# A macaron transformer layer on one NeuronCore: down projections in two parts, and a hand-written order of steps rearranged

## Chip, cores and metric

The kernel runs on one core of a Trainium2 chip. Its time is the device time of that core in microseconds (us). The kernel before takes 1202.03 us, the median of 3 runs (1201.96 to 1202.49).

## What is computed

The layer is FFN, attention, FFN, each on the layer-normed x and each added back to x. x has 16 sequences of 512 rows and 128 columns, in fp32; there are 16 heads of 8 columns, the FFN's hidden size is 384, and its weights wg, wu and wd are int32 times 1/127.

```python
def _L0_attn_ref(x, qkv_w, qkv_b, proj_w, proj_b):
    B, L, C = x.shape
    H, D = (NUM_HEADS, HEAD_DIM)
    scale = D ** (-0.5)
    qkv = x @ qkv_w.T + qkv_b
    qkv = qkv.reshape(B, L, 3, H, D).transpose(2, 0, 3, 1, 4)
    q, k, v = (qkv[0], qkv[1], qkv[2])
    cos, sin = rope_cos_sin(L, D)
    q = apply_rotary(q, cos, sin)
    k = apply_rotary(k, cos, sin)
    attn = jnp.einsum('bhqd,bhkd->bhqk', q, k) * scale
    attn = jax.nn.softmax(attn, axis=-1)
    out = jnp.einsum('bhqk,bhkd->bhqd', attn, v)
    out = out.transpose(0, 2, 1, 3).reshape(B, L, C)
    return out @ proj_w.T + proj_b

def _L0_ffn_ref(x, w_gate, w_up, w_down):
    gate = jnp.einsum('bsd,hd->bsh', x, wg)
    up = jnp.einsum('bsd,hd->bsh', x, wu)
    h = jax.nn.silu(gate) * up
    return jnp.einsum('bsh,dh->bsd', h, wd)

x = x + 0.5 * _L0_ffn_ref(_layernorm(x, axis=-1), w_gate, w_up, w_down)
x = x + _L0_attn_ref(_layernorm(x, axis=-1), qkv_w, qkv_b, proj_w, proj_b)
x = x + 0.5 * _L0_ffn_ref(_layernorm(x, axis=-1), w_gate, w_up, w_down)
```

## The kernel before

A batch is one sequence: four row tiles of 128. Attention has 16 heads in 4 groups of 4 and, for each head, 4 tiles of 128 keys, so 64 tiles (head, key tile) a batch. Each tile is computed twice. The `max` pass (L625) computes scores with queries on the partitions into one of three PSUM banks, and DVE reduces each to the negated maximum (L500). The `exp` pass (L613) computes the scores with keys on the partitions, the maximum already subtracted by an extra row of the operands, into one of two banks; ACT takes the exponential (L441), and PE multiplies four of these tiles by v into `pv_ps` (`pv`, L641). The operands of both passes sit on strips of 32 partitions, one a head, so up to four of these matmuls can run side by side.

**The order is written out by hand.** A batch has 32 steps. Step s of batch b holds exp tiles 2s and 2s+1 of this batch, and the max tiles 42 further on: exp, max, exp, max. The table `WHEN` (L40) gives every other piece of work an offset in steps against step 0 of its own batch: ("xT1", 0, -75) of batch 9 stands in step 32 x 9 - 75, which is step 21 of batch 6. An offset with .5 puts the work between the two exps of the step after. `plan` (L66) makes one list of this, PLAN, and each engine walks the same list and issues its own part of each piece, in this order and no other. So a piece that waits holds up all that is behind it on its engine. Work of five batches is in the list side by side: while batch 6 does its exps, FFN2 of batch 5 ends, FFN1 and qkv of batch 8 run, and batch 9 and 10 begin.

Pieces, in the order a batch meets them (n is 1, 2 or 3 for the three norms):

- `load` (SP): x of the batch into `x_in`. `statsn` in two halves and `aggrn` (DVE L549, L556; POOL L354): mean, variance, 1/std. `normn` (POOL L365): `x_hat`.
- `xTn` (PE L597): four transpositions of x_hat into a dense bank; ACT copies them out (L447, L450). `split1`, `split3` (POOL L344, L346): the copy is split into a high and a low part.
- `gate`, `up` in three parts j (PE L661, three matmuls each), `silu` in three parts (ACT tanh L474, then DVE L530), `hid` (DVE L537): silu times up.
- `down` in four parts, one a row tile (PE L668), `ffn1`, `ffn2` (DVE L563, L577): the add to x. `res` (POOL L380): x plus the bias of the projection.
- `qkv` in four parts (PE L675, ACT copy L459), `rope` in four parts (POOL), `kT`, `qT` (PE L597), `kSplit`, `qSplit` (POOL), `place` (SP, 28 transfers into the strips), `vAug` (POOL L414).
- `neg`, `maxT`, `rows`: the maxima of 8 heads, transposed (PE L631), copied (ACT L463), put into the operands by SP. exps of tiles 32 on wait for the second of these.
- `oCopy` (ACT L468), `oT` (PE), `oDiv` (DVE L518, L523), twice a batch: PV's result copied, transposed, divided. `attnT`, `proj` (PE), `attnAdd` (DVE L571). `store` (SP L311).

**The two dense banks.** All pieces on PE other than max, exp and pv write to `dense_ps`, two PSUM banks taken in turn in the order of PLAN (`number_uses`, L91). The k-th use has bank k modulo 2, and PE waits before it until use k - 2 has been read (L605). For a gate the reader is silu, for an up hid, for a transposition ACT's copy, for down the add. In the kernel before all four downs are one use, in one bank, read by one add of 512 columns. In what follows [0] and [1] name the bank as batch 6 has it; a batch has 29 uses (31 after the change), so the two swap from one batch to the next.

In batch 6 the steps 20 to 22 read, on PE behind each step's exp, max, exp, max: gate2.2 [0], pv.9 | up2.2 [1], xT1 [0] | pv.10, oT.0 [1]. Step 9 has nothing on PE behind its exps and maxes, and steps 13 and 15 have qkv.2, qkv.3 and xT3. The line that sorts the pieces within a batch, so that pv comes ahead and oCopy, oT and oDiv behind:

```python
for what, x, when in sorted(WHEN, key=lambda e: (e[0] != "pv", e[0] in ("oCopy", "oT", "oDiv"))):
    at.setdefault(STEPS * b + when, []).append((what, b, x))
```

Pieces of an earlier batch come ahead of those of a later one in the same step, whatever they are.

Of the kernel before, what the change touches and what calls it, by code (L numbers as in the profile page):

```python
# [47 lines left out]
    ("xT2", 0, -54), ("qkv", 0, -53), ("qkv", 1, -53), ("qkv", 2, -51), ("qkv", 3, -51),  # L48
# [17 lines left out]
def plan():  # L66

    at = {}
    for b in range(B):
        for what, x, when in sorted(WHEN, key=lambda e: (e[0] != "pv", e[0] in ("oCopy", "oT", "oDiv"))):  # L70
            at.setdefault(STEPS * b + when, []).append((what, b, x))
    out = []
    for step in range(math.floor(min(at)), math.ceil(max(at)) + 1):
        for n in (2 * step, 2 * step + 1):
            if n % 2:
                out += at.get(step - 0.5, [])
            if 0 <= n < B * TILES:
                out.append(("exp", *divmod(n, TILES)))
            if 0 <= n + LEAD < B * TILES:
                out.append(("max", *divmod(n + LEAD, TILES)))  # L80
        out += at.get(step, [])
    return out
# [8 lines left out]
def number_uses():  # L91


    use, done, gate, stat = {}, {}, {}, {}
    for st in PLAN:
        what, b, x = st
        if what in DENSE_USERS and not (what.startswith("down") and x):
            use[st] = len(use)
        if what in DENSE_USERS and not (what.startswith("down") and x < T - 1):
            done[(what, b, 0) if what.startswith("down") else st] = len(done)  # L100
        if what.startswith("gate"):
            gate[st] = len(gate)
        if what.startswith("aggr"):
            stat[st] = len(stat)
    return use, done, gate, stat


def macaron_layer(nc, x, qkv_w, qkv_b, proj_w, proj_b, w_gate, w_up, w_down, rope_cos, rope_sin, out):
    USE, DONE, GATE, STAT = number_uses()
    GATES = list(GATE)  # L110
    with ExitStack() as ctx:  # L111
# [136 lines left out]

        def flat(t):
            return t[:].rearrange("p t c -> p (t c)")  # L250
# [13 lines left out]
        def _(sp):  # L264
# [22 lines left out]
            def run(st):  # L287
# [21 lines left out]
                elif what == "store":  # L309
                    wait_read(sp, ("down2", b, 0))  # L310
                    sp.dma_start(out_d[b], y_out[:]).then_inc(stored, 16)  # L311
# [167 lines left out]
        def _(dve):  # L479
# [13 lines left out]
            def run(st):  # L493
# [45 lines left out]
                elif what.startswith("stats"):  # L539
                    n = int(what[-1]) - 1  # L540
                    src = (x_in[b % 2], x_ffn1, x_attn)[n]
                    if not x:
# [3 lines left out]
                        else:  # L546
                            wait_read(dve, ((("down1", b, 0)), ("proj", b, 0))[n - 1])
# [10 lines left out]
                elif what == "ffn1":  # L558
                    st = ("down1", b, 0)
# [3 lines left out]
                    nc.vector.tensor_tensor(flat(x_ffn1), dense_ps[k][:], flat(x_in[b % 2]), ALU.add).then_inc(dense_read[k], 1)  # L563
                elif what == "attnAdd":
# [3 lines left out]
                    if b >= 1:  # L568
                        wait_read(dve, ("down2", b - 1, 0))
                    dve.wait_ge(res_ready, b + 1)  # L570
                    nc.vector.tensor_tensor(flat(x_attn), dense_ps[k][:], flat(x_res[b % N_RES]), ALU.add).then_inc(dense_read[k], 1)  # L571
                elif what == "ffn2":
                    st = ("down2", b, 0)
# [3 lines left out]
                    nc.vector.tensor_tensor(flat(y_out), dense_ps[k][:], flat(x_attn), ALU.add).then_inc(dense_read[k], 1)  # L577
# [4 lines left out]
        def _(pe):  # L582
# [17 lines left out]
            def run(st):  # L600
# [62 lines left out]
                elif what.startswith("down"):  # L663
                    k = bank((what, b, 0))
# [5 lines left out]
                    if x == T - 1:  # L670
                        ins.then_inc(dense_ready, 1)
# [48 lines left out]
```

## Time and profile before

| | |
|---|---|
| median of the timed runs | 1202.03 us |
| time of the profiled execution | 1211.47 us |
| its span, first to last instruction | 1209.6 us |
| PE busy (matmul) | 1044.6 us, 86%, 6349 instructions |
| PE weight loads, beside it | 491.3 us, 41% |
| DVE busy | 879.3 us, 73%, 1812 instructions |
| ACT busy | 719.5 us, 59% |
| POOL busy | 549.9 us, 45% |
| the DVE max reductions (L500), 1024 of them | 666.5 us |
| the exps on ACT (L441), 1024 | 557.1 us |
| mean granted clock of TensorE | 0.936 |

Busy time is the union of the recorded instructions of an engine. A matmul record starts when it is issued and its end is modelled, and the next one starts before that end, so PE busy doesn't mean PE at its peak. In a timeline row the first number is the start in us from the start of the span, the second the duration; what stands in brackets at the end is how long the engine was idle before, and who released it. The execution has three stages: some 120 us until the first exp, 16 batches of exps one behind the other, and about 37 us behind the last exp, in which the last FFN2 runs alone. A batch in the middle is 66.46 us long; times such as 555.72 in the rows lie in batch 6, whose step 0 starts at 516.06.

### The profile page before, as it was taken

Reading aid. Unit: us, or ns where it says so; the run is one execution under the profiler, and the core shown is the slowest. Engines: PE = TensorE matmul, PEld = TensorE weight load, DVE = VectorE, ACT = ScalarE, POOL = GpSimd, SP = SyncE. Lnnn points to the kernel's source line nnn. Section 1 sums busy time; section 2 is a strip of 40 time slices with the busy share of each in tenths; the row PEclk is TensorE's granted clock in tenths of the full one; section 3 lists DMA queues with packets and bytes.
Section 4 is the critical chain, followed back from the end, with each engine's and each line's share of the span. In section 5 each row is a group of like instructions: output and inputs, shape, how many; then the busy total and the mean of one; then the engine's idle time right before and its main releaser. Section 6 shows DMA issues by size and latency. Waiting matters only on the chain. (4 is left out here: it accounts for less than half of the span.)

```text
span 1209.6 us, 18358 instructions
## 1 busy us (share of the span) xinstructions
PE 1044.6 (86%) x6349; PEld 491.3 (41%) x6349; DVE 879.3 (73%) x1812; ACT 719.5 (59%) x1351; POOL 549.9 (45%) x599
## 2 busy tenths in 40 slices
PE   3368989898989999898989999898989899888984
PEld 2234434444434344444434344444444343333333
DVE  2138788787878888887878788787878787688412
ACT  1111677666676767676666667576666667576650
POOL 5756254734463644536353635547354617120202
PEclk8676999999999999999999899999999999799786
DMA  1020102020201102020202011020202010110000
GB/s 55 13 64 17 50 3 64 10 56 11 59 17 41 35 24 52 11 62 13 56 11 54 23 30 45 11 65 10 56 11 65 3 48 19 35 31 11 2 9 9
DMA packets 27323, 38.12 MB, mean 32 GB/s; under 512 B 8096, under 2 KB 9760, under 8 KB 27232
## 3 DMA queue, kind: packets, MB, share of 16 engines
q1 hardware_dynamic: 27232, 36.96, 11.7%
q8 instruction: 51, 0.84, 0.3%
q14 instruction: 40, 0.33, 0.1%
HBM read 5.34 MB, written 4.19 MB: 8 GB/s over the span
## 5 line engine op out<-in xcount | busy, mean ns | idle before, releaser
L500 DVE TENSOR_REDUCE neg_max<-max_ps 128x1 f32<-128x512 f32 x1024 | 666.5, 685 | 202.4 <-PE max_ps L625 199.1
L441 ACT ACTIVATE probs<-exp_ps 128x512 f32<-128x512 f32 x1024 | 557.1, 598 | 217.2 <-PE exp_ps L613 215.3
L613 PE MATMUL exp_ps<-q_op,k_op 32*128 32x512 f32 x1024 | 319.2, 508 | 21.6 <-ACT probs L441 21.4
L625 PE MATMUL max_ps<-k_op,q_op 32*128 32x512 f32 x1024 | 329.7, 511 | 3.5 <-DVE neg_max L500 2.8
L641 PE MATMUL pv_ps<-probs,v_aug 128*32 128x512 f32 x2048 | 282.3, 624 | 1.2 <-ACT probs L441 1.2
L613 PEld LDWEIGHTS exp_ps<-q_op,k_op 32*128 32x128 f32 x1024 | 126.4, 186 | 277.9 <-ACT probs L441 190.0
L625 PEld LDWEIGHTS max_ps<-k_op,q_op 32*128 32x128 f32 x1024 | 130.6, 187 | 24.6 <-DVE neg_max L500 20.7
L354 POOL TENSOR_SCALAR var_eps<-mean_var 128x4 f32<-128x4 f32 x48 | 11.2, 234 | 274.8 <-DVE mean_var L556 274.6
L530 DVE SCALAR_TENSOR_TENSOR silu<-tanh,dense_ps 128x512 f32<-128x512 f32 x96 | 65.2, 679 | 61.2 <-ACT tanh L474 61.2
L668 PE MATMUL dense_ps<-w_downT,hid 128*128 128x128 f32 x768 | 102.8, 285 | 6.1 <-DVE hid L537 4.5
L668 PEld LDWEIGHTS dense_ps<-w_downT,hid 128*128 128x128 f32 x768 | 91.5, 193 | 22.3 <-issue 16.6
L474 ACT ACTIVATE tanh<-dense_ps 128x512 f32<-128x512 f32 x96 | 57.7, 601 | 70.3 <-PE dense_ps L661 68.5
L414 POOL TENSOR_TENSOR v_aug<-qkv,b_qkv 128x128 f32<-128x128 f32 x64 | 27.2, 456 | 117.9 <-PE pv_ps L641 117.9
L597 PE MATMUL dense_ps<-ident,x_hat 128*128 128x128 f32 x192 | 35.2, 311 | 39.4 <-POOL x_hat L365 26.3
L641 PEld LDWEIGHTS pv_ps<-probs,v_aug 128*32 128x32 f32 x2048 | 40.7, 109 | 66.3 <-issue 59.8
L537 DVE TENSOR_TENSOR hid<-silu,dense_ps 128x512 f32<-128x512 f32 x96 | 65.3, 680 | 2.2 <-PE dense_ps L661 1.0
L675 PE MATMUL dense_ps<-w_qkvT,xT 128*128 128x384 f32 x128 | 55.9, 566 | 4.0 <-ACT xT L450 3.8
L661 PE MATMUL dense_ps<-3_hi,w_gate_hi 128*128 128x512 f32 x48 | 24.5, 510 | 32.4 <-DVE silu L530 20.5
L365 POOL TENSOR_SCALAR x_hat<-x_in,mean_var,rstd 128x128 f32<-128x128 f32 x64 | 50.3, 798 | 3.2 <-issue 3.0
L365 POOL TENSOR_SCALAR x_hat<-x_ffn,mean_var,rstd 128x128 f32<-128x128 f32 x64 | 50.2, 798 | 3.2 <-issue 3.0
L365 POOL TENSOR_SCALAR x_hat<-x_attn,mean_var,rstd 128x128 f32<-128x128 f32 x64 | 50.2, 798 | 3.2 <-issue 3.0
L344 POOL CAST 3_hi<-3_whole 128x512 fp32r<-128x512 f32 x16 | 9.8, 611 | 91.7 <-ACT 3_whole L447 91.7
(99 smaller groups left out, 1172.9 us busy)
## 6 DMA issues: line engine op xcount, KB each, us to landing
q_op<-q_hi SPq DMA_DIRECT2D x128, 64.0 KB
k_op<-k_hi SPq DMA_DIRECT2D x128, 64.0 KB
x_in<-L_attn_x SPq DMA_DIRECT2D x16, 256.0 KB, 2.7
q_op<-q_lo SPq DMA_DIRECT2D x64, 64.0 KB
k_op<-k_lo SPq DMA_DIRECT2D x64, 64.0 KB
out<-y_out SPq DMA_DIRECT2D x16, 256.0 KB, 2.0
q_op<-zeros SPq DMA_DIRECT2D x64, 16.0 KB
q_op<-max_rows SPq DMA_DIRECT2D x64, 16.0 KB
```

Source lines behind the costliest of these rows:

```text
L365: ins = nc.gpsimd.tensor_scalar(x_hat[n][:, t, :], src[:, t, :], mean_var[n][:, t, 0:1], rstd[n][:, t:t + 1], ALU.subtract, ALU.mult)
L441: nc.scalar.activation(probs[:, t, hs, :], exp_ps[n % N_EXP][:], ACT.Exp).then_inc(exp_done, 1)
L474: nc.scalar.activation(tanh[:, x, :], dense_ps[bank(st)][:], ACT.Tanh, scale=0.5).then_inc(tanh_ready, 1)
L500: nc.vector.tensor_reduce(neg_max[x // PAIR_TILES][:, t, 4 * half + hs:4 * half + hs + 1], max_ps[m % N_MAX][:], AX_X, ALU.max, negate=Tru ...
L530: nc.vector.scalar_tensor_tensor(silu[n % 2][:], tanh[:, x, :], 1.0, dense_ps[k][:], ALU.add, ALU.mult).then_inc(dense_read[k], 1)
L537: nc.vector.tensor_tensor(hid[:, x, :], silu[n % 2][:], dense_ps[k][:], ALU.mult).then_inc(dense_read[k], 1)
L597: ins = nc.tensor.transpose(dense_ps[k][:, tile(t)], src(t), ident[:])
L613: nc.tensor.matmul(exp_ps[n % N_EXP][:], operand["k"][b % 2][head_strip(hs), g, tile(t)], operand["q"][b % 2][head_strip(hs), g, :], start ...
L625: nc.tensor.matmul(max_ps[m % N_MAX][:], operand["q"][b % 2][head_strip(hs), g, tile(t)], operand["k"][b % 2][head_strip(hs), g, :], start ...
L641: ins = nc.tensor.matmul(pv_ps[head_strip(hs), :], v_aug[b % 2][:, t, g, hs, :], probs[:, t, hs, :], start=(x % 8 == 0), stop=(x % 8 == 7))
L668: ins = nc.tensor.matmul(dense_ps[k][:, tile(x)], hid[:, j, tile(x)], w_downT[:, j, :], start=(j == 0), stop=(j == J - 1))
L675: nc.tensor.matmul(dense_ps[k][:, 0:3 * C], xT_2[:, tile(x)], w_qkvT[:], start=True, stop=True).then_inc(dense_ready, 1)
```

## The change

The table of offsets is edited, down's four parts become two uses of a bank each, each with its own add of 256 columns, and the sort is made over all batches of a step, so that pv is first in a step whatever batch it belongs to.

In steps of a batch's exps, modulo 32, on the engines where they stand:

| piece | step before | step after |
|---|---|---|
| xT1, split1 | 21 | 9 |
| xT3, split3 | 15 | 13 |
| qkv.3 | 13 | 15 |
| load | 18 | 10 |
| stats1.0, stats1.1 | 23, 24 | 13, 14 |
| aggr1 | 25 | 15 |
| norm1 | 25 | 23 |
| norm3, stats3.1 | 10, 9 | 9, 8.5 |
| first add of FFN1, second | one add, 3.5 | 1.5, 3.5 |
| stats2.0, stats2.1, aggr2 | 4, 4.5, 5 | 3, 4, 4.5 |
| first add of FFN2, second | one add, 25.5 | 23.5, 25.5 |
| pv against oT.1 in step 2, gate2.2 in step 20 | behind | ahead |

The banks, in use order: down.0 and down.1 are [0], the piece between (oT.1 or kT) [1], down.2 and down.3 [0] again, so that these wait for the first add. attnAdd and the store now wait for both adds of FFN2, stats2.1 for the second of FFN1.

```diff
-    ("load", 0, -110), ("stats1", 0, -105), ("stats1", 1, -104), ("aggr1", 0, -103), ("norm1", 0, -103),
-    ("xT1", 0, -75), ("split1", 0, -75),
+    ("load", 0, -118), ("stats1", 0, -115), ("stats1", 1, -114), ("aggr1", 0, -113), ("norm1", 0, -105),
+    ("xT1", 0, -87), ("split1", 0, -87),
...
-    ("down1", 0, -63), ("down1", 1, -63), ("down1", 2, -61), ("down1", 3, -61), ("ffn1", 0, -60.5),
-    ("stats2", 0, -60), ("stats2", 1, -59.5), ("aggr2", 0, -59), ("norm2", 0, -59), ("res", 0, -58),
-    ("xT2", 0, -54), ("qkv", 0, -53), ("qkv", 1, -53), ("qkv", 2, -51), ("qkv", 3, -51),
+    ("down1", 0, -63), ("down1", 1, -63), ("ffn1", 0, -62.5), ("down1", 2, -61), ("down1", 3, -61), ("ffn1", 1, -60.5),
+    ("stats2", 0, -61), ("stats2", 1, -60), ("aggr2", 0, -59.5), ("norm2", 0, -59), ("res", 0, -58),
+    ("xT2", 0, -54), ("qkv", 0, -53), ("qkv", 1, -53), ("qkv", 2, -51), ("qkv", 3, -49),
...
-    ("stats3", 0, 40), ("stats3", 1, 41), ("aggr3", 0, 41), ("norm3", 0, 42),
-    ("xT3", 0, 47), ("split3", 0, 47),
+    ("stats3", 0, 40), ("stats3", 1, 40.5), ("aggr3", 0, 41), ("norm3", 0, 41),
+    ("xT3", 0, 45), ("split3", 0, 45),
...
-    ("down2", 0, 55), ("down2", 1, 55), ("down2", 2, 57), ("down2", 3, 57), ("ffn2", 0, 57.5), ("store", 0, 58),
+    ("down2", 0, 55), ("down2", 1, 55), ("ffn2", 0, 55.5), ("down2", 2, 57), ("down2", 3, 57), ("ffn2", 1, 57.5), ("store", 0, 58),
...
-        for what, x, when in sorted(WHEN, key=lambda e: (e[0] != "pv", e[0] in ("oCopy", "oT", "oDiv"))):
+        for what, x, when in WHEN:
             at.setdefault(STEPS * b + when, []).append((what, b, x))
+    for steps in at.values():
+        steps.sort(key=lambda st: (st[0] != "pv", st[0] in ("oCopy", "oT", "oDiv")))
...
-        if what in DENSE_USERS and not (what.startswith("down") and x):
+        if what in DENSE_USERS and not (what.startswith("down") and x % 2):
             use[st] = len(use)
-        if what in DENSE_USERS and not (what.startswith("down") and x < T - 1):
-            done[(what, b, 0) if what.startswith("down") else st] = len(done)
+        if what in DENSE_USERS and not (what.startswith("down") and x % 2 == 0):
+            done[(what, b, x - 1) if what.startswith("down") else st] = len(done)
...
                 elif what == "store":
                     wait_read(sp, ("down2", b, 0))
+                    wait_read(sp, ("down2", b, 2))
...
+                    elif n == 1:
+                        wait_read(dve, ("down1", b, 2))
...
                 elif what == "ffn1":
-                    st = ("down1", b, 0)
+                    st = ("down1", b, 2 * x)
...
-                    nc.vector.tensor_tensor(flat(x_ffn1), dense_ps[k][:], flat(x_in[b % 2]), ALU.add).then_inc(dense_read[k], 1)
+                    nc.vector.tensor_tensor(halves(x_ffn1, x), dense_ps[k][:, half_cols(x)], halves(x_in[b % 2], x),
+                                            ALU.add).then_inc(dense_read[k], 1)
...
                         wait_read(dve, ("down2", b - 1, 0))
+                        wait_read(dve, ("down2", b - 1, 2))
...
                 elif what.startswith("down"):
-                    k = bank((what, b, 0))
+                    k = bank((what, b, x // 2 * 2))
...
-                    if x == T - 1:
+                    if x % 2:
                         ins.then_inc(dense_ready, 1)
```

ffn2 is changed as ffn1 is.

## Rows read from the trace of the kernel before

**Rows 1.** First line of the page: span and instructions

```profile
span 1209.6 us, 18358 instructions
```

**Rows 2.** Busy time by stretch: us, PE, PEld, DVE, ACT, POOL, clock, DMA

```profile
516.06:582.52 66.46, 60.74 (x397) 28.64 (x397) 54.66 (x114) 44.57 (x85) 33.64 (x36) 1.00 0.13 35
524.02:536.37 12.35, 11.96 (x78) 5.01 (x77) 11.89 (x34) 7.99 (x15) 5.92 (x9) 1.00 0.30 74
650.26:719.46 69.20, 63.75 (x399) 29.64 (x398) 54.74 (x114) 44.68 (x85) 33.64 (x36) 0.95 0.13 34
```

**Rows 3.** Timeline of PE in batch 6, steps 20 to 23: start us, us, what

```profile
555.72 0.49 PE L661 MATMUL dense_ps<-3_hi,w_gate_hi 128*128 128x512 f32 x1 [1.39 <-DVE silu L530]
...
556.61 1.07 PE L641 MATMUL pv_ps<-probs,v_aug 128*32 128x512 f32 x8
557.61 0.49 PE L613 MATMUL exp_ps<-q_op,k_op 32*128 32x512 f32 x1
...
560.11 0.66 PE L597 MATMUL dense_ps<-ident,x_hat 128*128 128x128 f32 x4 [1.10 <-DVE silu L530]
560.69 0.50 PE L613 MATMUL exp_ps<-q_op,k_op 32*128 32x512 f32 x1
...
562.61 0.66 PE L597 MATMUL dense_ps<-ident,oT 128*128 128x128 f32 x4 [0.41 <-DVE hid L537]
563.19 0.49 PE L613 MATMUL exp_ps<-q_op,k_op 32*128 32x512 f32 x1
```

**Rows 4.** Timeline of DVE in the same stretch

```profile
558.17 1.29 DVE L500 TENSOR_REDUCE neg_max<-max_ps 128x1 f32<-128x512 f32 x2 [1.31 <-PE max_ps L625]
...
561.26 0.69 DVE L500 TENSOR_REDUCE neg_max<-max_ps 128x1 f32<-128x512 f32 x1 [1.21 <-PE max_ps L625]
```

**Rows 5.** Timeline of PE in batch 13, steps 21 to 23

```profile
1026.96 0.49 PE L613 MATMUL exp_ps<-q_op,k_op 32*128 32x512 f32 x1
...
1028.30 0.49 PE L613 MATMUL exp_ps<-q_op,k_op 32*128 32x512 f32 x1
...
1030.63 0.50 PE L613 MATMUL exp_ps<-q_op,k_op 32*128 32x512 f32 x1
```

**Rows 6.** Timeline of PE in batch 6, steps 10, 13, 17 and 26

```profile
533.48 0.49 PE L613 MATMUL exp_ps<-q_op,k_op 32*128 32x512 f32 x1 [0.39 <-ACT probs L441]
...
541.07 1.56 PE L675 MATMUL dense_ps<-w_qkvT,xT 128*128 128x384 f32 x4
...
548.27 0.47 PE L661 MATMUL dense_ps<-3_hi,w_gate_hi 128*128 128x512 f32 x1 [0.65 <-POOL 3_lo L346]
...
571.06 0.66 PE L597 MATMUL dense_ps<-ident,rot_a 128*128 128x128 f32 x4 [0.41 <-DVE y_out L577]
```

**Rows 7.** Timeline of POOL in batch 6: norm3, split3

```profile
537.56 3.14 POOL L365 TENSOR_SCALAR x_hat<-x_attn,mean_var,rstd 128x128 f32<-128x128 f32 x4 [0.20 <-issue]
546.15 0.61 POOL L344 CAST 3_hi<-3_whole 128x512 fp32r<-128x512 f32 x1 [5.45 <-ACT 3_whole L447]
```

**Rows 8.** Groups by line, DVE: busy us, mean ns, idle before

```profile
L523 DVE TENSOR_TENSOR attn<-dense_ps,recip 128x128 f32<-128x128 f32 x64 | 15.6, 286 | 1.1
...
L563 DVE TENSOR_TENSOR x_ffn<-dense_ps,x_in 128x512 f32<-128x512 f32 x16 | 10.9, 683 | 6.2 <-PE dense_ps L668 6.2
```

**Rows 9.** Timeline of DVE in batch 6, steps 3, 8 and 12

```profile
522.61 0.69 DVE L500 TENSOR_REDUCE neg_max<-max_ps 128x1 f32<-128x512 f32 x1 [0.73 <-PE max_ps L625]
...
531.43 0.69 DVE L500 TENSOR_REDUCE neg_max<-max_ps 128x1 f32<-128x512 f32 x1 [0.33 <-PE max_ps L625]
...
541.19 1.29 DVE L500 TENSOR_REDUCE neg_max<-max_ps 128x1 f32<-128x512 f32 x2 [0.67 <-PE max_ps L625]
```

**Rows 10.** Timeline of SP in batch 6: the last place transfer issued

```profile
533.34 0.59 SPq L267 DMA_DIRECT2D q_op<-zeros  x1
```

**Rows 11.** The page's part 6: issues, KB each, us to landing

```profile
x_in<-L_attn_x SPq DMA_DIRECT2D x16, 256.0 KB, 2.7
```

**Rows 12.** Timeline of PE at the end: the last down

```profile
1203.54 2.92 PE L668 MATMUL dense_ps<-w_downT,hid 128*128 128x128 f32 x24 [1.51 <-DVE hid L537]
```

More of the change, by code:

```diff
@@ L247, in tile, with half_cols, halves @@
             return slice(t * P, (t + 1) * P)
+        def half_cols(x):
+            return slice(2 * P * x, 2 * P * (x + 1))
+        def halves(t, x):
+            return t[:, 2 * x:2 * x + 2, :].rearrange("p t c -> p (t c)")
         def flat(t):
@@ L546, in run @@
                         else:
-                            wait_read(dve, ((("down1", b, 0)), ("proj", b, 0))[n - 1])
+                            wait_read(dve, (("down1", b, 0), ("proj", b, 0))[n - 1])
+                    elif n == 1:
+                        wait_read(dve, ("down1", b, 2))
                     for t in (2 * x, 2 * x + 1):
@@ L572, in run @@
                 elif what == "ffn2":
-                    st = ("down2", b, 0)
+                    st = ("down2", b, 2 * x)
                     k = bank(st)
@@ L576, in run @@
                     wait(dve, stored, 16 * b)
-                    nc.vector.tensor_tensor(flat(y_out), dense_ps[k][:], flat(x_attn), ALU.add).then_inc(dense_read[k], 1)
+                    nc.vector.tensor_tensor(halves(y_out, x), dense_ps[k][:, half_cols(x)], halves(x_attn, x),
+                                            ALU.add).then_inc(dense_read[k], 1)
             program(run, setup, ("xT1", 0, 0))
```

## The prediction

> **What bounds the kernel now.** I read the page first: in its span of 1209.6 us [rows 1] neither TensorE (PE) nor VectorE (DVE) is full, so the question is who waits for whom. The busy table by batch [rows 2] gives the unit: a batch in the middle takes 66.46 us, PE's records cover 60.74 us of it and DVE's 54.66. Batches 1 to 12 all hold the same work and are 66.4 to 66.7 us long, but for three in which the granted clock fell to the lower level (1.2 of 2.4 GHz) for a while: the row of 69.20 us at a mean clock of 0.95 is one, another is as long, and the third is longer by 1.3 us. Twelve such batches are two thirds of the span, so what is lost in one of them counts twelve times.
>
> Then I read one batch in order of time, PE beside DVE. Within a step PE issues exp, max, exp, max (four matmuls on four row strips, about 0.43 us together), then what the plan puts behind them: a PV (1.00 us, from 556.61 to 557.61), a transposition (0.58 us, from 560.11 to 560.69), a gate or up alone (0.89 us), two downs (about 1.5 us). Adding these for 32 steps gives some 55 us, so PE stands or is held back for some 11 us of each batch, in small pieces. The largest lie together in steps 20 to 22 [rows 3]: gate2.2 comes 1.39 us late, for the silu that frees its bank; xT1 comes 1.10 us late, for the next silu; oT comes 0.41 us late, for hid2.2. DVE isn't full there either: it idles 1.31 and 1.21 us before a max, waiting for PE [rows 4]. So in this stretch PE and DVE wait for each other in turn, through the two dense banks, and the order on PE is what bounds. Elsewhere it is otherwise: from step 4 to step 10 (524.02 to 536.37) DVE is busy 11.89 of 12.35 us [rows 2], and PE waits for it.
>
> **Part 1, xT1 out of step 21 into step 9.** Removed in step 21: a transposition of 0.58 us and its wait of 1.10 us, both on PE's path. Batch 13 of the same trace has no xT1 left to do, and shows the stretch without it: step 21 takes 1.34 us (1026.96 to 1028.30) and step 22 2.33 us [rows 5], where batch 6 takes 3.09 (557.61 to 560.70) and 2.50. Together 1.92 us less; I take 1.8, since there the DVE was a little more behind. Added in step 9: the same 0.58 us. PE idles 0.39 us before the exp of step 10 [rows 6], whose bank ACT is still reading, and right behind it the max waits another 0.2 us or so for DVE. With xT1 between, the exp comes 0.1 us later and the max and PV no later. Cost 0 to 0.2 us; I take 0. If that cover were gone it would be 0.58. Its copy on ACT pushes the exps of step 10 back by half a microsecond, but the PV there needs only those of step 9. Its split on POOL now stands ahead of split3, but behind norm3, where POOL idles 5.45 us [rows 7]; a split takes at most 2.1 (from 546.15 to gate2.0's start at 548.27).
>
> **Part 2, xT3 from step 15 to 13, qkv.3 from 13 to 15.** gate2.0 in step 17 comes 0.65 us late, for split3 on POOL [rows 6]. norm3 ends at 537.56 + 3.14 = 540.70 [rows 7]; PE comes to xT3 in step 13 where qkv.2 now starts, at 541.07 [rows 6], so it is ready, with 0.4 us to spare. split1 is through by 542.8, split3 by 544.9, 2.7 us before gate2.0 wants them. That ends the 0.65 us. Steps 13 to 17 also even out: a transposition in place of a qkv lets step 14's exps start when ACT is ready. Worked through for each step, 0.7 us. rope.0 needs qkv.3, now 2 us later, but POOL only came to rope.0 behind split3, which is now earlier, so rope ends no later, and kT has some 5 us to spare.
>
> **Part 3, PV first.** On PE this changes two steps of a batch: in step 2 PV stands ahead of oT (same sum, nothing waits), and in step 20 ahead of gate2.2. There PV's 1.00 us fits into the 1.39 us wait: gain 1.0, 0.4 stays.
>
> **Part 4, down in two parts.** DVE adds twice 256 columns in place of 512. No row has this size. The add of 512 takes 0.683 us, a PSUM operation of 128 columns 0.286 [rows 8]; between them, 256 columns take 0.418. So a pair costs 0.836, or 0.153 more than one, twice a batch: 0.31 us of DVE. Bounds: 0.57 (two of 128) to 1.37 for a pair. Against it, the first part moves to where DVE idles. In step 2 it is hidden (DVE idles 0.73 us before the max of step 3), so the full stretch behind it loses 0.683 - 0.418 = 0.26 us and takes 0.2 back on PE at proj, behind which DVE idles 0.33 us [rows 9]. In FFN2, the wait of qT for ffn2 in step 26, 0.41 us [rows 6], ends, since the bank ahead of it is kT's; gate1.0 wants ffn2.1 half a step later and finds it done. Gain 0.48 with what hangs on it. The new wait of down.2 for ffn.0 has 0.7 us in hand. The Trainium skill (VectorE: DVE Perf Modes, Rules for kernel authors) advises keeping the number of DVE operations small; by that page's table of costs (The TRN2 errata; 120 cycles and one for each column, at 0.96 GHz) a pair would be an estimated 0.78 us, 0.12 more than one. The durations in the rows agree with a fixed part of about 0.15 us.
>
> **Part 5, stats1, aggr1 and load earlier.** 1.3 us of DVE work leave steps 23 to 25 and go to 13 to 15, where DVE has idle pieces like the 0.67 us at 541.19 [rows 9]; no path gains or loses. stats1 now stands in DVE's queue at about 542.2, ahead of every max, and needs the load. SP issues that behind the last of the place transfers (533.34 + 0.59) [rows 10], and a load lands 2.7 us later [rows 11]: 536.7, 5.5 us early. rows.1, behind the load on SP, is wanted only after the copy of maxT.1, in step 12.
>
> **The sum.** A batch: 1.8 + 0.7 + 1.0 + 0.2 + 0.5 = 4.2 us, to 62.3 us. Twelve: 50.4. Batches 13 and 14, without xT1 to move, keep parts 2 to 4: 2.4 and 2.0. Batch 0 has no FFN2: 0.8. The end: its last down takes 2.92 us and an add follows [rows 12]; in halves 0.27 us less, and batch 14's FFN2 gives 1.7: 2.0. The start: xT1 of batch 2 leaves the path (up to twice 0.58 us, as the clock is mostly low there) and the halves of down1 shorten batch 1's chain by 0.7; 1.9. All together 59.5 us. The profiled execution spans 1209.6 us and its time is 1211.47; less 59.5 it would be 1152.0. The median of the timed runs is 1202.03, 9.4 lower, about what the clock's three falls in the middle (1.3, 2.7 and 2.7 us) and a little more make. I take the same 59.5 from it: 1142.5, and say 1143.
>
> **Rivals.** (a) *The waits come back one place on.* If norm3 isn't through when xT3 is wanted (only 0.4 us are in hand, and PE comes sooner), PE stands at xT3, and what part 2 brings is gone; if tanh and silu of gate2.2 also come late, as ACT and DVE are behind, part 3 goes too. Then a batch gains 2.5, the whole about 37: 1165. For it: thin slack. Against: aggr3 comes earlier too, as stats3.1 moves half a step forward. (b) *The clock.* After the stretch where PE waits for DVE, the granted clock fell in three of the twelve batches, 1.3 to 2.7 us each [rows 2]. xT1 makes this stretch denser. If timed runs had such falls and lose them, another 6.7 us go: 1136. The Trainium skill (TensorE: Matmul & The Clock Gate, A second HAM failure mode: psum-queue depth-cycling) says that small idle pieces between groups of matmuls make the clock swing; by that rule this rival would be right. The other way, a fall of 2.7 us in each of the twelve takes 32 us back: 1175. (c) *Slower: DVE is the bound.* If what PE gives up in waits DVE takes as its own, all that stays of the change is 0.31 us more of DVE in each batch: 16 x 0.31 = 5 us, 1207. This decides only if DVE has no idleness between steps 17 and 27; [rows 4] show 2.5 us in two rows. With operations at the upper bound of a pair (1.37) it would be 16 x 2 x 0.69 = 22 us. (d) *Step 9 isn't empty.* xT1 costs its 0.58 there: twelve times 7 us less gain, 1150.
>
> **Chances.** Forecast with (d): 0.74. (a): 0.11. (b): 0.07 for 1136, 0.04 for 1175. (c): 0.04. The range takes in the forecast, (b)'s 1136 and (d), and goes part of the way to (a): 1134 to 1162. Faster by over 0.2% (about what a measurement of this kernel can tell from no change) 0.95, within 0.2% 0.02, slower 0.03.
>
> **What would show it.** A middle batch of 62.3 us. xT1 between the max of step 9 and the exp of step 10, with DVE's order there as dense as now. Step 21 at 1.3 to 1.4 us. gate2.2 late by 0.4 to 0.5 us, behind a PV. gate2.0 and qT with no wait. The half add at 0.42 us. I am wrong if PE's wait for x_hat or for x_in appears, if a batch is above 64 us, or if the clock falls in most batches.

## The result, and the profile after

The changed kernel takes 1142.61 us (median of 4 runs, 1140.18 to 1145.27), the kernel before beside it 1202.26 us (4 runs, 1201.96 to 1204.22). The ratio is 0.950, with an interval of 0.948 to 0.953. The gain is 59.65 us, where 59.5 was forecast. The total is right to 0.15 us. That it is so close is luck: the table below has misses of both signs, the largest at the start.

The page of the profiled execution, whose own time is 1145.27 us:

```profile
span 1143.7 us, 18451 instructions
PE 1027.2 (90%) x6349; PEld 487.5 (43%) x6349; DVE 878.8 (77%) x1844; ACT 713.7 (62%) x1351; POOL 549.7 (48%) x599
PEclk8765899999999999999999999999999999999776
```

The span is 65.9 us shorter than that of [rows 1], and PE's records cover 90% of it. DVE has 32 instructions more and no more busy time. The clock row is at full speed from the sixth of the 40 slices to the last three: no fall is left in the middle, where the row of 69.20 us in [rows 2] had one. Busy time by stage, kernel after (columns: stretch, its length, then PE, weight loads, DVE, ACT and POOL with their instructions, mean clock, DMA share, GB/s); the rows are the time to the first exp, batches 0, 6, 13 and 14, and batch 15 with what lies behind it:

```profile
0.00:123.61 123.61, 68.72 (x213) 40.75 (x213) 48.23 (x116) 18.19 (x34) 76.39 (x93) 0.71 0.15 37
123.61:183.17 59.56, 52.98 (x327) 22.47 (x327) 48.32 (x96) 40.73 (x78) 25.65 (x24) 0.95 0.11 26
494.34:556.55 62.21, 60.36 (x397) 28.58 (x397) 54.45 (x116) 44.20 (x85) 33.68 (x36) 1.00 0.14 37
930.17:989.62 59.45, 55.82 (x376) 25.48 (x375) 51.03 (x104) 42.25 (x81) 27.47 (x28) 1.00 0.13 34
989.62:1046.00 56.38, 50.91 (x330) 21.41 (x331) 48.00 (x92) 38.94 (x74) 7.96 (x12) 1.00 0.14 36
1046.00:1143.66 97.66, 74.06 (x354) 34.34 (x354) 30.60 (x68) 42.90 (x79) 12.53 (x16) 0.75 0.02 6
```

And the kernel before, the time to the first exp, batch 13, and batch 15 with the end:

```profile
0.00:120.64 120.64, 66.27 (x213) 39.32 (x213) 47.24 (x114) 18.23 (x34) 76.67 (x93) 0.73 0.14 37
985.39:1049.85 64.46, 59.02 (x375) 26.25 (x375) 51.02 (x102) 42.63 (x81) 27.46 (x28) 0.94 0.12 32
1111.48:1209.60 98.12, 74.11 (x354) 34.21 (x354) 30.38 (x66) 43.04 (x79) 12.57 (x16) 0.75 0.02 6
```

| stage | before | after | difference | forecast |
|---|---|---|---|---|
| start, to the first exp | 120.64 | 123.61 | +2.97 | -1.9 |
| batch 0 | 60.13 | 59.56 | -0.57 | -0.8 |
| batches 1 to 12 | 804.62 | 747.00 | -57.62 | -50.4 |
| batch 13 | 64.46 | 59.45 | -5.01 | -2.4 |
| batch 14 | 61.63 | 56.38 | -5.25 | -2.0 |
| batch 15 and the end | 98.12 | 97.66 | -0.46 | -2.0 |
| span | 1209.6 | 1143.7 | -65.9 | -59.5 |

A middle batch takes 62.21 to 62.27 us (one of the twelve 62.43), against 66.46: 4.23 us less, twelve times 50.8. The other 6.8 us in that row are the three falls of the clock, which the changed kernel hasn't. Batches 13 and 14 of before also ran at a mean clock of 0.94 and 0.93. These are spans of the two profiled executions; a timed run has no trace, and of the 59.65 us between the medians only the sum is known.

**The middle batch, in order of time.** The stretch of [rows 3] after the change, PE at the end of step 19, in step 20 and in step 22 (its last row is an oT):

```profile
531.60 1.07 PE L655 MATMUL pv_ps<-probs,v_aug 128*32 128x512 f32 x8
533.06 0.49 PE L675 MATMUL dense_ps<-3_hi,w_gate_hi 128*128 128x512 f32 x1 [0.40 <-DVE silu L539]
...
533.96 0.49 PE L627 MATMUL exp_ps<-q_op,k_op 32*128 32x512 f32 x1
...
537.11 0.66 PE L611 MATMUL dense_ps<-ident,oT 128*128 128x128 f32 x4
```

PV stands ahead of gate2.2, whose wait of 1.39 us is down to 0.40. Step 21 lasts 1.32 us (533.96 to 535.28, before 3.09), and oT has no wait. Step 9 with xT1 in it:

```profile
511.05 0.66 PE L611 MATMUL dense_ps<-ident,x_hat 128*128 128x128 f32 x4
511.63 0.50 PE L627 MATMUL exp_ps<-q_op,k_op 32*128 32x512 f32 x1
511.64 0.50 PE L639 MATMUL max_ps<-k_op,q_op 32*128 32x512 f32 x1
```

Step 9 lasts 1.20 us (510.43 to 511.63), before 1.17 (532.31 to 533.48): the 0.58 us of xT1 fill what was idle. POOL, answering to [rows 7]:

```profile
515.34 3.13 POOL L374 TENSOR_SCALAR x_hat<-x_attn,mean_var,rstd 128x128 f32<-128x128 f32 x4 [0.20 <-issue]
...
521.50 1.27 POOL L355 TENSOR_TENSOR 3_lo<-3_whole,3_hi 128x512 fp32r<-128x512 f32 x1
```

norm3 ends at 518.47, xT3 starts on PE at 519.08: 0.6 us in hand, no wait. split3 is through at 522.77, 2.8 us before gate2.0 (525.58). What is left of PE's waits in this batch, in the view of waits (us in total, times, the longest):

```profile
PE dense_ps L675 <- DVE silu L539: 0.8, 2, 0.4
PE dense_ps L645 <- DVE silu L539: 0.4, 1, 0.4
PE dense_ps L689 <- ACT xT L459: 0.3, 1, 0.3
PE dense_ps L675 <- DVE hid L546: 0.2, 1, 0.2
```

The half adds of FFN1, in the groups by line with shapes kept apart (busy, mean ns of one, idle before); those of FFN2 take the same 416 ns:

```profile
L574 DVE TENSOR_TENSOR x_ffn<-dense_ps,x_in 128x256 f32<-128x256 f32 x32 | 13.3, 416 | 5.6 <-PE dense_ps L682 5.6
```

416 ns, where 418 was read off between two rows. A pair is 0.832 us, so above the estimate of 0.78 from the table of the Trainium skill (VectorE: DVE Perf Modes, The TRN2 errata); the measurement decides.

### The profile page after: what moved, and what is told of

Its sections match the earlier page's. It is cut to its first block and busy times, and to the rows that moved or that the text cites. A ratio compares the mean times of both kernels' runs of the same rounds, so it can differ in the third digit from the quotient of the medians.

```text
span 1143.7 us, 18451 instructions
## 1 busy us (share of the span) xinstructions
PE 1027.2 (90%) x6349; PEld 487.5 (43%) x6349; DVE 878.8 (77%) x1844; ACT 713.7 (62%) x1351; POOL 549.7 (48%) x599
## 5 line engine op out<-in xcount | busy, mean ns | idle before, releaser
L639 PE MATMUL max_ps<-k_op,q_op 32*128 32x512 f32 x1024 | 326.1, 507 | 3.5 <-DVE neg_max L509 3.1
L655 PE MATMUL pv_ps<-probs,v_aug 128*32 128x512 f32 x2048 | 277.1, 613 | 1.2 <-ACT probs L450 1.2
L682 PEld LDWEIGHTS dense_ps<-w_downT,hid 128*128 128x128 f32 x768 | 92.8, 196 | 22.7 <-issue 18.9
L365 POOL TENSOR_TENSOR rstd<-var_eps,minus_half 128x4 f32<-128x4 f32 x48 | 49.6, 1033 | 4.0
L407 POOL TENSOR_TENSOR rot_b<-qkv,sin_t 128x512 f32<-128x512 f32 x32 | 47.7, 1514 | 0.0
```

The costliest lines, as they stand in the source:

```text
L365: nc.gpsimd.tensor_tensor(rstd[n][:], var_eps[n][:], minus_half[:], ALU.pow).then_inc(rstd_ready[n], 1)
L639: nc.tensor.matmul(max_ps[m % N_MAX][:], operand["q"][b % 2][head_strip(hs), g, tile(t)], operand["k"][b % 2][head_strip(hs), g, :], start ...
L655: ins = nc.tensor.matmul(pv_ps[head_strip(hs), :], v_aug[b % 2][:, t, g, hs, :], probs[:, t, hs, :], start=(x % 8 == 0), stop=(x % 8 == 7))
L682: ins = nc.tensor.matmul(dense_ps[k][:, tile(x)], hid[:, j, tile(x)], w_downT[:, j, :], start=(j == 0), stop=(j == J - 1))
```

## The experiments

All are variants of the changed kernel but two, which change one thing in the kernel before. "Middle batch" is the length of one batch in the middle of the profiled execution. The kernel before ran on the same chip beside each group, with medians of 1202.87 to 1205.25 us; every ratio below is to those runs.

**Each part undone.** If the parts of the sum are right and independent, undoing one gives back its term.

xT1 back in step 21:

```diff
-    ("xT1", 0, -87), ("split1", 0, -87),
+    ("xT1", 0, -75), ("split1", 0, -75),
```

> The changed kernel with the first x-hat transposition and its split back in step 21 (everything else as changed). My theory, that PE's order in steps 20 to 22 is what bounds there: xT1 waits again for silu2.2 and costs its own 0.58 us on the path, so a middle batch grows by about 1.8 us, from 62.2 to 64.0, and the kernel by 12 x 1.8 = 21 us or so. Step 9 gets shorter by nothing, as PE waits there for ACT and DVE anyway. Rival (step 9 isn't empty, or DVE is the bound in steps 20 to 22): a batch grows by 1.2 us or less, under 15 us in all. Clock: if this transposition is what keeps the clock up in the stretch behind step 9, one or more middle batches show a mean granted clock under 1.00 again.

Measured: 1163.02 us, 0.967 [0.966, 0.969]; middle batch 64.06. All twelve middle batches of the profiled execution keep the full clock, so it doesn't hang on the place of this transposition alone.

xT3 and qkv.3 back:

```diff
-    ("xT2", 0, -54), ("qkv", 0, -53), ("qkv", 1, -53), ("qkv", 2, -51), ("qkv", 3, -49),
+    ("xT2", 0, -54), ("qkv", 0, -53), ("qkv", 1, -53), ("qkv", 2, -51), ("qkv", 3, -51),
...
-    ("xT3", 0, 45), ("split3", 0, 45),
+    ("xT3", 0, 47), ("split3", 0, 47),
```

> The changed kernel with xT3 and split3 back in step 15 and qkv.3 back in step 13. Theory: gate2.0 waits for split3 again, about 0.65 us, and a middle batch grows by 0.7 us to 62.9; in all 14 x 0.7 = 10 us more, less what the start wins back, as rope of batch 1 gets its qkv.3 earlier (up to 2 us). Rival: POOL's queue now has split1 ahead and rope waits behind aggr1, so nothing but the place of the wait changes, and a batch stays within 0.3 us of 62.2.

Measured: 1154.96 us, 0.960 [0.958, 0.962]; middle batch 62.91. The wait of gate2.0 for split3 is back, in the view of waits:

```profile
PE dense_ps L675 <- POOL 3_lo L355: 0.6, 1, 0.6
```

The start was not shorter but longer, 125.94 us: the first sign that its cause wasn't what I thought.

The sort by batch back:

```diff
-        for what, x, when in WHEN:
+        for what, x, when in sorted(WHEN, key=lambda e: (e[0] != "pv", e[0] in ("oCopy", "oT", "oDiv"))):
...
-    for steps in at.values():
-        steps.sort(key=lambda st: (st[0] != "pv", st[0] in ("oCopy", "oT", "oDiv")))
```

> The changed kernel with the sort made within each batch again, so that PV comes behind gate2.2 in step 20 (and behind oT in step 2). Theory: gate2.2 waits 1.4 us instead of 0.4 and PV's 1.00 us comes behind it: a middle batch grows by 1.0 us to 63.2, the kernel by 15 x 1.0 = 15 us. Rival: the silu of part 2 was waited for in turn, so PV's place only moves the wait: under 0.4 us a batch.

Measured: 1160.15 us, 0.965 [0.963, 0.966]; middle batch 63.17. The wait that PV covered is back in full, on PE:

```profile
538.38 0.50 PE L673 MATMUL dense_ps<-3_hi,w_gate_hi 128*128 128x512 f32 x1 [1.40 <-DVE silu L537]
```

Down in one part, with one bank and one add, the rest as changed (the down, ffn, stats2 and aggr2 lines of the table and the bank bookkeeping as in the kernel before):

```diff
-    ("down2", 0, 55), ("down2", 1, 55), ("ffn2", 0, 55.5), ("down2", 2, 57), ("down2", 3, 57), ("ffn2", 1, 57.5), ("store", 0, 58),
+    ("down2", 0, 55), ("down2", 1, 55), ("down2", 2, 57), ("down2", 3, 57), ("ffn2", 0, 57.5), ("store", 0, 58),
...
-        if what in DENSE_USERS and not (what.startswith("down") and x % 2):
+        if what in DENSE_USERS and not (what.startswith("down") and x):
```

> The kernel before with every edit of the order (xT1, xT3, qkv.3, load, stats1, aggr1, norm1, stats3.1, norm3, PV first), but down in one bank with one add of 512 columns, and stats2 and aggr2 where they were. Theory: qT waits for ffn2 again (0.4 to 0.5 us) and steps 4 to 8 take the whole add of 512 (0.2 us): a middle batch grows by 0.7 us to 62.9, the kernel by about 10 us, and the last FFN2 by 0.27 us. DVE's busy time falls by 16 x 0.31 = 5 us. Rival, that DVE's time is what counts: the kernel gets faster by up to 5 us.

Measured: 1151.01 us, 0.957 [0.955, 0.958]; middle batch 63.00. It is slower by 0.77 us a batch, with 0.16 us less of DVE time: batch 6 has 54.29, against the 54.45 of the kernel after.

```profile
498.36:561.36 63.00, 60.78 (x399) 28.63 (x398) 54.29 (x114) 44.20 (x85) 33.72 (x36) 1.00 0.14 36
```

So the sum of DVE's work isn't what bounds the batch, and rival (c) falls. DVE's busy time over the whole span is 875.2 us, 3.6 less than the 878.8 of the kernel after, where 5 was expected. The batch is longer in two places. Steps 4 to 10 take 12.36 us against 12.09, since proj (step 7) starts 13.73 us into the batch in place of 13.46; and step 26 takes 2.50 us against 2.02, since qT waits for the whole add of FFN2 again. The rows are proj here, proj in the kernel after (its batch 6 begins at 494.34), and the wait of qT:

```profile
512.09 1.16 PE L685 MATMUL dense_ps<-w_projT,attnT 128*128 128x128 f32 x8
```

```profile
507.80 1.16 PE L697 MATMUL dense_ps<-w_projT,attnT 128*128 128x128 f32 x8
```

```profile
PE dense_ps L599 <- DVE y_out L579: 0.4, 1, 0.4
```

load, stats1, aggr1, norm1 back:

```diff
-    ("load", 0, -118), ("stats1", 0, -115), ("stats1", 1, -114), ("aggr1", 0, -113), ("norm1", 0, -105),
+    ("load", 0, -110), ("stats1", 0, -105), ("stats1", 1, -104), ("aggr1", 0, -103), ("norm1", 0, -103),
```

> The changed kernel with load, stats1, aggr1 and norm1 back in steps 18, 23, 24 and 25. Theory: these 1.3 us of DVE's work lie beside idle pieces in either place, and down.2 still finds ffn2.0 done with 0.4 us or so in hand, so a middle batch stays at 62.2 (within 0.15). At the start aggr1 of batch 3 no longer stands ahead of rope of batch 1 on POOL, so the first exp comes up to 1.5 us earlier. Rival: the freed 1.3 us on DVE in steps 23 to 25 are a part of the gain: a batch grows by 0.5 to 1.3 us, the kernel by 6 to 15.

Measured: 1141.05 us (1133.25 to 1144.01), 0.945 [0.941, 0.950]; middle batch 62.23. Part 5 is worth nothing in a batch, as forecast. The first exp comes at 122.21 us, 1.40 earlier than in the kernel after, where up to 1.5 was expected.

**Two parts alone, on the kernel before.** The same table line of xT1 (21 to 9), and the new sort, each by itself:

> The kernel before with xT1 and split1 in step 9, and nothing else. Theory: steps 21 and 22 lose 1.9 us, as batch 13 of the kernel before shows, and step 9 costs nothing: a middle batch takes 64.6 in place of 66.46; the kernel 12 x 1.85 = 22 us less, and up to 7 us less where no middle batch has the clock fall. Rival: without the rest, PE only comes to the wait of the next silu or hid sooner, and a batch gains under 1 us.

Measured: 1179.69 us, 0.981 [0.977, 0.984]; middle batch 64.57.

> The kernel before with the sort over all batches (PV first in every step), and nothing else. Theory: PV's 1.00 us goes into the 1.39 us wait of gate2.2: a middle batch takes 65.5, the kernel 15 us less. xT1 then follows gate2.2 by the same distance and waits the same 1.1 us. Rival: the wait of xT1 for silu2.2 grows by what gate2.2 gains, and a batch gains under 0.4 us. Clock: falls in middle batches, if they come from the stretch of steps 6 to 10, which is as before here, remain in some batches.

Measured: 1185.06 us, 0.984 [0.979, 0.989]; middle batch 65.50.

What each part is worth in a middle batch:

| part | forecast | undone | alone on before |
|---|---|---|---|
| xT1, 21 to 9 | 1.8 | 64.06 - 62.23 = 1.83 | 66.46 - 64.57 = 1.89 |
| xT3 and qkv.3 | 0.7 | 62.91 - 62.23 = 0.68 | |
| PV first | 1.0 | 63.17 - 62.23 = 0.94 | 66.46 - 65.50 = 0.96 |
| down in halves | 0.7 | 63.00 - 62.23 = 0.77 | |
| stats1, load | 0 | 0.00 | |
| sum | 4.2 | 4.22 | |

The parts add up to the whole (66.46 - 62.23 = 4.23), within 0.01 us: none leans on another.

**The start.** After the change it takes 2.97 us more. POOL between 93.96 and 105.33, kernel after:

```profile
93.96 0.23 POOL L363 TENSOR_SCALAR var_eps<-mean_var 128x4 f32<-128x4 f32 x1 [9.75 <-DVE mean_var L567]
94.27 1.03 POOL L365 TENSOR_TENSOR rstd<-var_eps,minus_half 128x4 f32<-128x4 f32 x1
95.28 2.34 POOL L399 TENSOR_TENSOR qkv<-qkv,b_qkv 128x1024 f32<-128x1024 f32 x1
...
103.01 2.34 POOL L413 TENSOR_TENSOR rot_a<-rot_a,rot_b 128x1024 f32<-128x1024 f32 x1
```

And PE there:

```profile
105.50 1.09 PE L611 MATMUL dense_ps<-ident,rot_a 128*128 128x128 f32 x4 [1.12 <-POOL rot_a L413]
```

Rope of batch 1 starts at 95.28; in the kernel before, at 89.32. Two things stand ahead of it: its input comes later, as qkv.3 is two steps later, and aggr1 of batch 3, moved ahead by the change, waits 9.75 us on POOL for a sum of DVE. Then kT waits 1.12 us for rope. In the middle neither costs anything. The experiment takes both away, for the start alone:

```diff
+            if b == 1 and (what, x) == ("qkv", 3):
+                when = -51
+            if b == 3 and what in ("stats1", "aggr1"):
+                when += 8
```

> The changed kernel with two exceptions at the start alone: qkv.3 of batch 1 is back beside qkv.2, and stats1 and aggr1 of batch 3 come 8 steps later, so that rope of batch 1 waits for neither. In the changed kernel the first exp comes at 123.6 us, 3.0 us later than before, where I had forecast 1.9 us earlier. Theory A: late rope is the cause of most of it (kT of batch 1 waits 1.1 us for rope, DVE then idles 2.0 us): rope starts some 4 us earlier, kT doesn't wait, first exp at about 121.5. Theory B: the low clock, which in the changed kernel holds without a break from 78.5 to 112.6 us, is the cause: first exp stays within 0.7 us of 123.6. Middle batches stay at 62.2.

Measured: 1139.29 us (1134.8 to 1139.86), 0.945 [0.942, 0.949]. The start is 122.54 us, 1.07 less, between what the two theories said. The rows show the wait gone:

```profile
91.36 2.34 POOL L403 TENSOR_TENSOR qkv<-qkv,b_qkv 128x1024 f32<-128x1024 f32 x1 [7.51 <-ACT qkv L472]
```

```profile
104.38 1.11 PE L615 MATMUL dense_ps<-ident,rot_a 128*128 128x128 f32 x4
```

Rope starts at 91.36 and kT has no wait. So this edit gives back 1.1 of the 3.0 us, about the 1.12 us that kT waited. But the mean clock of the start is also higher, 0.75 against 0.71, so it isn't shown that all of the 1.1 is rope's. The rest isn't settled. In the kernel after the clock is at the lower level from 78.5 to 112.6 without a break, before from 75.7 to 85.9 and 92.8 to 109.8. But down in one part, and stats1 back, start in 123.76 and 122.21 us, and xT1 back and xT3 back, which move towards the kernel before, in 124.70 and 125.94; while xT1 alone and PV alone on the kernel before give 120.57 and 119.74. The mean clock of the start doesn't sort them either: xT1 alone has 0.77 and the kernel before 0.73, with starts of 120.57 and 120.64 us. No order of mine explains this series, and two kernels that differ in the place of one added operation (below) are a microsecond apart, 123.74 and 124.76.

**Is DVE the bound in steps 3 to 10?** The prediction said that there PE waits for DVE. Then a DVE operation more costs its time. One add of 128x384 in SBUF, into a buffer that nobody reads, behind DVE's part of step 6; and, for comparison, in step 12:

```diff
+    ("extra", 0, 6),
...
+        scratch = sb("scratch", [P, 3 * C])
...
+                elif what == "extra":
+                    nc.vector.tensor_tensor(scratch[:], b_qkv[:], b_qkv[:], ALU.add).then_inc(passed, 1)
```

> The changed kernel with one more DVE operation a batch, an add of 384 columns into a buffer that nothing reads (about 0.5 us), at the end of step 6. Theory: between steps 3 and 10 DVE is the bound and PE waits for its maxes, so the whole of it counts: a middle batch grows by 0.4 to 0.5 us to 62.7. Rival, that only PE's order bounds: no change.

Measured: 1141.68 us, 0.947 [0.943, 0.952]; middle batch 62.27, so 0.04 us for an operation of 0.55. A clear miss. Steps 4 to 10 of batch 6, first in the kernel after, then with the operation:

```profile
502.29:514.38 12.09, 12.07 (x81) 5.39 (x81) 11.83 (x34) 8.37 (x16) 6.13 (x9) 1.00 0.37 97
```

```profile
502.68:514.81 12.13, 12.10 (x82) 5.40 (x82) 12.13 (x35) 8.37 (x16) 6.49 (x9) 1.00 0.39 95
```

DVE goes from 11.83 of 12.09 to 12.13 of 12.13 us, and the stretch is 0.04 longer. The operation takes 0.47 us from its start to the start of the next. Where that goes the rows of DVE tell, from the first max behind aggr2 to attnAdd (`x_attn`), in the kernel after and with the operation:

```profile
506.06 3.13 DVE L509 TENSOR_REDUCE neg_max<-max_ps 128x1 f32<-128x512 f32 x5
509.45 0.69 DVE L509 TENSOR_REDUCE neg_max<-max_ps 128x1 f32<-128x512 f32 x1 [0.26 <-PE max_ps L639]
510.06 0.68 DVE L584 TENSOR_TENSOR x_attn<-dense_ps,x_res 128x512 f32<-128x512 f32 x1
```

```profile
506.45 1.85 DVE L511 TENSOR_REDUCE neg_max<-max_ps 128x1 f32<-128x512 f32 x3
508.22 0.55 DVE L564 TENSOR_TENSOR scratch<-b_qkv 128x384 f32<-128x384 f32 x1
508.69 1.88 DVE L511 TENSOR_REDUCE neg_max<-max_ps 128x1 f32<-128x512 f32 x3
510.49 0.68 DVE L588 TENSOR_TENSOR x_attn<-dense_ps,x_res 128x512 f32<-128x512 f32 x1
```

Six maxes take 4.00 us up to attnAdd without the operation and 4.04 with it. PE has proj in front of the next max there (507.80, 1.16 us), so DVE runs out of maxes and waits; the operation stands in just this time and uses 0.43 us of it. The 0.04 us that are left stay to the end of step 10, on DVE as on PE. So the run shows room behind proj and no more. Ahead of proj it is otherwise: with down in one part and stats2 later, proj came 0.27 us later. What an operation more would cost in steps 4, 5 or 8 to 10 no run shows.

> The same additional DVE operation, but at the end of step 12, where DVE idles 0.67 us or so before the next max. Theory: it is hidden, and a middle batch stays within 0.1 of 62.2. Rival, that DVE's busy time counts wherever it lies (as the small gain of work taken off DVE would have it): 62.7 as in the other run.

Measured: 1143.27 us (1139.5 to 1146.2), 0.949 [0.943, 0.954]; middle batch 62.23, no cost, as expected.

**The waits that are left.** In the changed kernel gate2.2, maxT and gate1.2 wait some 0.4 us each for a silu. Yet DVE does that silu only behind a max for which it stands idle:

```profile
548.28 0.69 DVE L509 TENSOR_REDUCE neg_max<-max_ps 128x1 f32<-128x512 f32 x1 [0.75 <-PE max_ps L639]
548.89 0.68 DVE L539 SCALAR_TENSOR_TENSOR silu<-tanh,dense_ps 128x512 f32<-128x512 f32 x1
```

So four silus go half a step forward, ahead of that max:

```diff
-    ("gate1", 0, -69), ("up1", 0, -69), ("silu1", 0, -68.5), ("hid1", 0, -68),
-    ("gate1", 1, -67), ("up1", 1, -67), ("silu1", 1, -66.5), ("hid1", 1, -66),
+    ("gate1", 0, -69), ("up1", 0, -69), ("silu1", 0, -69), ("hid1", 0, -68),
+    ("gate1", 1, -67), ("up1", 1, -67), ("silu1", 1, -67), ("hid1", 1, -66),
...
-    ("gate2", 0, 49), ("up2", 0, 49), ("silu2", 0, 49.5), ("hid2", 0, 50),
-    ("gate2", 1, 51), ("up2", 1, 51), ("silu2", 1, 51.5), ("hid2", 1, 52),
+    ("gate2", 0, 49), ("up2", 0, 49), ("silu2", 0, 49), ("hid2", 0, 50),
+    ("gate2", 1, 51), ("up2", 1, 51), ("silu2", 1, 51), ("hid2", 1, 52),
```

> The changed kernel with four silus half a step ahead (silu2.0, silu2.1, silu1.0, silu1.1 at the end of the step of their gate, ahead of the first max of the next step instead of behind it). Theory: the four waits left on PE in steps 20 to 30 (gate2.2 0.40, maxT 0.41, gate1.1 0.15, gate1.2 0.41) hang on silus that stand behind a max on DVE while their tanh has long been done and DVE idles 0.3 to 1.0 us: silu comes 0.6 to 1.1 us earlier and the waits go. A middle batch takes 60.9 in place of 62.2 (-1.3), the kernel 15 to 20 us less. Rival: the maxes behind the silus come later and PE waits for a max bank instead: a batch gains under 0.5 us.

Measured: 1119.12 us, 0.929 [0.924, 0.935]; middle batch 60.63. Both are more than expected: 1.6 us a batch for 1.3, and 23.5 us in all for 15 to 20. Batches 1 to 12 give 19.2 of them, the start 2.5 and batch 0 2.9, where the mean clock also rose from 0.95 to 1.00. maxT has no wait, and gate1.1 still one, for hid:

```profile
535.00 0.60 PE L645 MATMUL dense_ps<-ident,max_parts 128*16 128x128 f32 x4
...
536.28 0.50 PE L675 MATMUL dense_ps<-1_hi,w_gate_hi 128*128 128x512 f32 x1 [0.24 <-DVE hid L546]
```

The last kernel has this, hid1.0 at -68.5 in place of -68, and the edit of the start:

> The kernel of the run with the silus half a step ahead, with hid1.0 also half a step ahead (between the two maxes of step 28), and with the start's order as in the run that let rope of batch 1 go first. Theory: gate1.1 waits 0.24 us for hid1.0 there, which stands behind two maxes; one max less ends the wait, a middle batch takes 60.4 in place of 60.63, and the first exp comes about 1.1 us earlier than with the silus alone (121.1, so 120.0). The kernel about 4 us less, 1115. Rival: hid1.0 ahead holds up the second max of step 28 and with it the exps behind: a batch stays at 60.6; and the start's 1.1 us were the clock's doing, which comes out otherwise here.

Measured: 1112.48 us (1108.12 to 1113.82), 0.920 [0.914, 0.926]; the fastest of all, 30 us under the changed kernel. Its start takes 119.45 us. Batch 6:

```profile
477.53:537.89 60.36, 59.87 (x397) 28.72 (x397) 54.40 (x116) 44.08 (x85) 33.68 (x36) 1.00 0.15 38
```

## Why the prediction was right in its total, and where it was wrong

**Right: parts 1 to 5 of the middle batch, in size and place.** Each term is within 0.07 us of what undoing it gives; part 4's 0.2 and 0.5 came out as 0.27 in steps 4 to 10 and 0.48 in step 26. The order was worth 50.8 us in the twelve batches against 50.4. The signs that the prediction named are all in the profile after: xT1 in step 9 free, step 21 at 1.32 us, gate2.2 late by 0.40 behind PV, gate2.0 and qT without a wait, the half add at 0.416.

**Right once the clock is taken out: batches 13 and 14.** They gave 5.0 and 5.25 us, forecast 2.4 and 2.0. With PV first alone, batch 13 is undisturbed (clock 1.00) and takes 60.89 us, batch 14 57.63:

```profile
969.66:1030.55 60.89, 56.41 (x376) 25.72 (x376) 50.97 (x102) 42.34 (x81) 27.43 (x28) 1.00 0.13 34
```

Adding the 1.0 of that part, the kernel before without a fall would be near 61.9 and 58.6, which makes the order's gain 2.4 and 2.2. xT1 alone on the kernel before, which changes nothing in batch 14, has the full clock there too and takes 58.52 us. The rest is the lower clock of before's profiled execution.

**Wrong: the start.** The step that failed is "xT1 of batch 2 leaves the path [...]; 1.9". It came out at +3.0, a miss of 4.9 us. Undoing its two terms makes the start longer by 1.09 us (xT1 back) and 0.15 (down in one part), where up to 1.2 and 0.7 were counted, at mean clocks that differ a little. With it fell "rope ends no later, and kT has some 5 us to spare", which I had read in a middle batch and used for all: at the start rope is 6.0 us later and kT waits 1.12 us. I had costed stats1 and aggr1 as DVE work, and not as what POOL has to walk past; in the middle that wait is hidden, at the start it isn't. The edit that lets rope go first gives back 1.1 us of the miss; the rest is open.

**Wrong: the end.** Forecast -2.0, found -0.46 (98.12 to 97.66), at the same mean clock of 0.75. This stage can't be read to 1.5 us: the kernels of the experiments, alike in it but for one or two moves, took between 88.0 and 98.1 us there, at a mean clock of 0.90 to 0.75. Behind the last exp, where both have a mean clock of 0.64, the kernel before takes 37.28 us and the kernel after 37.27, so the 0.27 of the last down doesn't show in the time. What batch 14's FFN2 gains at full clock, put at 1.7, stays open.

**Half wrong: rival (b), at 0.07.** In the profiled executions it happened beside the forecast: three falls before, none after, 6.8 us. All three began in step 10, right behind the stretch that the prediction names. The Trainium skill's rule (TensorE: Matmul & The Clock Gate, A second HAM failure mode: psum-queue depth-cycling) says that small idle pieces make the clock swing. The traces agree in part: of the kernel after and the ten variants of it, none has a fall in batches 1 to 12 (the kernel after is at full clock from 129.7 to 1064.9 us), while on the kernel before xT1 alone leaves one such batch, of 66.13 us, and PV first alone three, of 66.7. But xT1 back and the sort back have none either, though they bring waits of 1.1 and 1.4 us back. So which of the idle pieces matters isn't shown. As for the timed runs, those of the kernel before at 1201 to 1204 us have a mean clock of 0.946 to 0.953 over their span, and others at 1210 us a lower one of 0.938, near the profiled execution's 0.936. So most of them likely had fewer such falls to lose, which would be why the median came out at 1142.61 and not at 1136.

**Too wide: "DVE is busy 11.89 of 12.35 us [rows 2], and PE waits for it".** It holds ahead of proj, where less DVE work brought proj forward by 0.27 us, and this is what part 4 used. It doesn't hold for the whole stretch: behind proj 0.43 us of an added operation cost nothing. The prediction had the row that says so, DVE idle 0.33 us at 531.43 [rows 9], and I overlooked it when I expected 0.4 to 0.5 us from the run.

**The rivals (a), (c), (d).** (a), the wait for norm3: PE comes to xT3 0.6 us behind norm3's end, no wait. (c), DVE the bound: down in one part, with less DVE work, is slower by 0.77 us a batch. (d), step 9: 1.20 us against 1.17.

**How the errors cancel.** Profiled spans: start -1.9 forecast, +3.0 found; end -2.0, -0.5; against that the clock in the twelve batches, 6.8 us not in the sum, and about 5.6 in batches 13 and 14. With the start and the end counted as found, the order made 50.8 + 0.6 + 2.4 + 2.2 + 0.5 - 3.0 = 53.5 us, 6 less than forecast. The medians differ by 59.65. I can't place these 6 us: the timed runs have no trace, and their mean clocks are close, 0.946 to 0.953 before (those at 1201 to 1204 us) and 0.945 to 0.952 after.

## What to carry to other kernels

Where engines walk one hand-written order and share two banks, list for each wait on PE what it waits for and what else PE could do meanwhile: work that needs no bank (here PV) goes in front of the wait, and an operation whose input is ready goes in front of one for which its engine would stand idle. Here that edit of four half steps took another 23 us off the changed kernel. That an engine is 98% busy in a stretch doesn't tell what an operation on it costs there: 0.26 us less DVE work, ahead of a point where PE waited for it, gave 0.27, and 0.47 us more, behind it, cost 0.04. So look for the rows in which the engine stands idle, and say on which side of them the operation lies. Cost a moved piece on every engine that it passes, and in the start and the end by their own rows, not by those of the middle.

## What the hardware showed that I had not expected

The last stage runs at a clock that differs from one kernel to the next though the order there is almost the same: 88.03 us at 0.90 and 97.66 us at 0.75, so up to 10 us, more than down in halves brings in all (8.4 us by the medians).

```profile
1045.16:1133.19 88.03, 63.90 (x354) 30.80 (x354) 30.59 (x68) 42.51 (x79) 12.53 (x16) 0.90 0.02 7
```

And the added 128x384 operation took 546 ns at the median in step 6, but 983 in step 12 (engine, count: shortest, median and longest ns, first and last start):

```profile
L564 DVE TENSOR_TENSOR scratch<-b_qkv x16: 546/548/550, 138.3 to 1058.4; 128x384 f32<-128x384 f32 x16
```

```profile
L564 DVE TENSOR_TENSOR scratch<-b_qkv x16: 549/983/1000, 150.3 to 1067.4; 128x384 f32<-128x384 f32 x16
```

POOL works beside it in the second place; that this is the cause wasn't tried.
